# Graph-edge masks as 0 or 1 from VectorE's accumulating tensor_scalar, with the factor -1e30 in TensorE's weights

### What is the reference?

```python
def _L0_gnn_ref(x, adj, W, a, gamma, beta):
    h = (x @ W).reshape(n, heads, head_dim)              # 2048 x 4 x 32
    e = src[:, :, None] + dst.T[None, :, :]
    e = jnp.where(e > 0, e, ALPHA * e)
    mask = adj[:, None, :] > 0
    e = jnp.where(mask, e, NEG_INF)
    attn = jax.nn.softmax(e, axis=-1)
    out = jnp.einsum('nhm,mhd->nhd', attn, h)
...
def _L0_ffn_ref(x, Wq_pk, pk_keys, Wq, keys_table, values_table, Wo):
    kv_scores, indices = _pk(x, Wq_pk, pk_keys)          # 16 of 16384 rows, 8 heads
    k = jnp.einsum('bnhk,bnhkd->bnhd', kv_scores, keys_table[ind])
    v = jnp.einsum('bnhk,bnhkd->bnhd', kv_scores, values_table[ind])
    # then causal attention over q, k, v and a projection
...
x = x + _L0_gnn_ref(_layernorm(x, axis=-1), adj, ...)
x = x + _L0_ffn_ref(_layernorm(x, axis=-1)[None], ...)[0]
x = x + _L1_gnn_ref(_layernorm(x, axis=-1), adj, L1_gnn_H_v)
x = x + _L1_ffn_ref(_layernorm(x, axis=-1)[None], ...)[0]
```

### What was edited?

The two mask operations of VectorE give 1 where there is no edge and 0 elsewhere. The one in the loop over the tiles (15 executions) also writes the sum of each row of the mask to a column of `own_r`, which nobody reads there; the one in the start, for the first tile, has no sum. TensorE multiplies the mask by `hideb`, -1e30 on the diagonal, made once by GpSimd at the start. The new tile `hideb` takes 256 bytes of a partition; `pos_lo`, as large, is now kept in the second half of `keys`, which is written by the next sum only after `pos_lo` was read.

```diff
--- before.py
+++ after.py
@@ -190,6 +190,7 @@
         hits = scratch[:, :].bitcast(BF16)
         ident = sb("ident", [P, P])
         identb = sb("identb", [P, P], BF16)
+        hideb = sb("hideb", [P, P], BF16)
         sel_head = sb("sel_head", [96, GH, P], BF16)
         gamma_b = sb("gamma_b", [P, P])
         beta_b = sb("beta_b", [P, P])
@@ -210,11 +211,11 @@
         top = sb("top", [P, 2, K])
         pos = sb("pos", [P, 2, K], U32)
         pos_hi = sb("pos_hi", [P, 2, K], U32)
-        pos_lo = sb("pos_lo", [P, 2, K], U32)
         placeb = sb("placeb", [P, 2, 2, K], BF16)
         iota16b = sb("iota16b", [P, K], BF16)
         keys = sb("keys", [P, 2, 2, K])
         pos_far = keys[:, :, 0, :]
+        pos_lo = keys[:, :, 1, :].bitcast(U32)
         ranks = place[:, :, :, :].rearrange("p e c n -> p (e c n)").bitcast(BF16)\
             .rearrange("p (e c n b) -> p e c n b", e=2, c=2, b=2)
         top_d = sb("top_d", [P, 2, K])
@@ -764,6 +765,7 @@
             pool.affine_select(out=sel_head[:, :, :], in_=sel_head[:, :, :], compare_op=ALU.not_equal, fill=1.0,
                                base=-32, pattern=[[-1, GH], [0, P]], channel_multiplier=1)
             pool.iota(iota_i[:, :], [[1, P]], base=0, channel_multiplier=0)
+            pool.tensor_scalar(hideb[:, :], ident[:, :], HIDE, None, ALU.mult)
             pool.tensor_copy(identb[:, :], ident[:, :]).then_inc(c_pool, 1)
             pool.wait_ge(c_pool, 3)
             pool.affine_select(out=sel_head[:, :, :], in_=sel_head[:, :, :], compare_op=ALU.not_equal, fill=1.0,
@@ -910,7 +912,7 @@
                     after(pe, fast_used, 2 * m + u - 1)
                     for c in range(2 * u, 2 * u + 2):
                         cols = slice(c * 512, (c + 1) * 512)
-                        pe.matmul(wide[:, cols], identb[:, :], edge_hide[:, cols], start=True, stop=False)
+                        pe.matmul(wide[:, cols], hideb[:, :], edge_hide[:, cols], start=True, stop=False)
                         mm = pe.matmul(wide[:, cols], sel_head[:, m % STEPS, :], dst3[:, cols], start=False, stop=True)
                     mm.then_inc(fast_shown, 1)
 
@@ -1429,7 +1431,7 @@
                                          ALU.subtract, ALU.mult)
             last.then_inc(c_xn, 1)
             dve.wait_ge(c_adj, 16)
-            dve.tensor_scalar(edge_hide, masked_dst, 0.0, HIDE, ALU.is_le, ALU.mult).then_inc(hide_ready, 1)
+            dve.tensor_scalar(edge_hide, masked_dst, 0.0, None, ALU.is_le).then_inc(hide_ready, 1)
             dve.wait_ge(c_h, 1)
             for i in range(2):
                 tiles = 3 - 2 * i
@@ -1846,7 +1848,8 @@
                 if it["hide"] is not None:
 
                     dve.wait_ge(adj_in, 16 * it["hide"])
-                    dve.tensor_scalar(edge_hide, adj_next, 0.0, HIDE, ALU.is_le, ALU.mult).then_inc(hide_ready, 1)
+                    dve.tensor_scalar(edge_hide, adj_next, 0.0, None, ALU.is_le, ALU.add,
+                                      accum_out=own_r[:, 0:1]).then_inc(hide_ready, 1)
                 fetch(it["fetch"][0])
                 if g is not None:
                     close_graph(g)
```

### What does the profiler show before the change?

How to read it: one execution, slowest core, us unless ns; L and a number is a source line. 1 busy time by engine, 2 the same in 40 slices (tenths; PEclk the granted TensorE clock), 3 DMA queues, 4 the chain that set the end, 5 groups by cost and what they waited for, 6 DMA issues and landing times.

```text
span 2995.3 us, 41700 instructions
## 1 busy us (share of the span) xinstructions
PE 2099.3 (70%) x13560; PEld 1375.9 (46%) x13560; DVE 1620.0 (54%) x6397; ACT 1057.7 (35%) x2097; POOL 1982.8 (66%) x2075
## 2 busy tenths in 40 slices
PE   6565656576665757576767868787878877774888
PEld 4443334343343435344544545454556544443443
DVE  3685545546454646464564646565656655245641
ACT  3332323233232424242433424343434423232642
POOL 0377777777777777777777777777777777774000
PEclk8886868678787979797988979898989989796899
DMA  2244444443434343434444443434343343453310
GB/s 63 61 127 139 116 128 124 125 129 117 135 112 139 113 141 112 139 115 130 124 124 128 115 134 114 137 111 142 108 126 106 114 128 113 127 166 104 120 36 7
DMA packets 173064, 348.17 MB, mean 116 GB/s; under 512 B 38928, under 2 KB 94384, under 8 KB 170672
## 3 DMA queue, kind: packets, MB, share of 16 engines
q0 software_dynamic: 98304, 268.57, 31.1%
q1 hardware_dynamic: 71904, 71.71, 7.6%
q10 hardware_dynamic: 2640, 5.24, 0.5%
HBM read 333.83 MB, written 11.53 MB: 115 GB/s over the span
## 4 chain that ended last, share of the span: by engine, by line
POOL 52%; issue 18%; PE 18%; DVE 6%; ACT 4%; DMA 2%; DVEq 1%; SPq 0%; ACTq 0%; POOLq 0%
POOL ring L783 52%; PE acc L859 3%; PE wide L1035 2%; PE acc L435 2%; DMA ring<-in_kv_table,idxT 2%; PE turn L850 2%; PE rowsum L831 1%; PE wide L468 1%; PE wide L475 1%; DVE kv L1487 1%; PE wide L871 1%; PE wide L884 1%; PE turn L429 1%; ACT att_p L1182 1%; ACT att_p L1208 1%
## 5 line engine op out<-in xcount | busy, mean ns | idle before, releaser
L783 POOL DMA_INDIRECT ring<-in_kv_table,idxT x2048 | 1975.3, 964 | 748.3 <-issue 617.1
L831 PE MATMUL rowsum<-ring,w_block 128*32 128x256 f32 x4096 | 366.0, 447 | 488.6 <-DMA ring<-in_kv_table,idxT 474.2
L859 PE MATMUL acc<-kv,pt_sb 128*128 128x128 f32 x3968 | 570.3, 295 | 75.6 <-ACT pt_sb L1146 75.4
L859 PEld LDWEIGHTS acc<-kv,pt_sb 128*128 128x128 f32 x3968 | 515.6, 204 | 121.2 <-ACT pt_sb L1146 120.9
L1146 ACT ACTIVATE pt_sb<-turn 128x512 f32<-128x512 f32 (+3 forms) x544 | 292.2, 559 | 376.5 <-PE turn L850 375.9
L831 PEld LDWEIGHTS rowsum<-ring,w_block 128*32 128x32 f32 x4096 | 94.4, 116 | 702.3 <-DMA ring<-in_kv_table,idxT 517.9
L1035 PE MATMUL wide<-kv,qT 128*128 128x512 f32 (+3 forms) x576 | 269.7, 604 | 104.7 <-DVE gs L1487 90.0
L1487 DVE CUSTOM_DVE_ANT_0 kv<-wide,att_p 128x2048 f32<-128x2048 f32 x56 | 128.3, 2292 | 218.3 <-ACT att_p L1208 207.6
L1035 PEld LDWEIGHTS wide<-kv,qT 128*128 128x128 f32 x576 | 112.6, 213 | 236.2 <-issue 234.9
L1153 ACT ACTIVATE sums_sb<-rowsum 128x256 f32<-128x256 f32 x128 | 48.9, 382 | 464.1 <-PE rowsum L831 463.8
L850 PE MATMUL turn<-ident,kv 128*128 128x128 f32 x1024 | 179.3, 319 | 29.2 <-ACT kv L1169 8.6
(11 more groups left out here) (272 smaller groups left out, 3088.7 us busy)
## 6 DMA issues: line engine op xcount, KB each, us to landing
ring<-in_kv_table,idxT POOLq DMA_INDIRECT x2048
kv<-in_adj SPq DMA_DIRECT2D x27, 1024.0 KB, 5.3
wq_pair<-in_Wq SPq DMA_DIRECT2D x64, 128.0 KB
v_dram<-sums_sb SPq DMA_DIRECT2D x128, 64.0 KB
att_p<-in_Wo SPq DMA_DIRECT2D x16, 512.0 KB, 5.5
kv<-v_dram SPq DMA_DIRECT2D x15, 512.0 KB, 4.0
kv<-in_adj ACTq DMA_DIRECT2D x5, 1024.0 KB, 7.2
x_dram<-x SPq DMA_DIRECT2D x17, 64.0 KB
```

The costliest lines, as they stand in the source:

```text
L783: pool.indirect_dma_start(ring[:, slot, i, :], None, kv_table, bass.IndirectOffsetOnAxis(idxT[:, r % 2, u:u + 1], 0))\
L831: mm = pe.matmul(rowsum[32 * k:32 * k + 32, 0:ROW], w_block[:, at:at + 32], ring[:, slot, k, :], start=(tk == 0), stop=(tk == 3))
L859: mm = pe.matmul(dst, pt_sb[:, q % 2, b * P:(b + 1) * P], rhs(4 * q + b), start=(q + b == 0), stop=(q == len(widths) - 1 and b == widths[q ...
```

### How long did it take before?

| | |
|---|---|
| time, median of 3 runs | 2989.22 us (2985.01 to 2991.91) |
| the profiled execution's own time | 2997.26 us |
| its span in the profile | 2995.3 us |
| PE busy | 2099.3 us (70%), 13,560 instructions |
| DVE busy | 1620.0 us (54%), 6,397 instructions |
| ACT busy | 1057.7 us (35%) |
| POOL busy | 1982.8 us (66%), 2,075 instructions |
| chain that ended last | POOL 52%, issue 18%, PE 18%, DVE 6%, ACT 4%, DMA 2% |
| costliest line of that chain | POOL ring L783, 52% of the span |

### What was predicted before the run?

GpSimd's row fetches were taken to bound the kernel: 2989.2 us, less 10.2 for issues no longer stretched, plus 1.5 for VectorE's longer masks, gave 2980.5, told as 2980 us, 8 in 10 between 2973 and 2988.

### What happened to the run time?

New time over old: 0.997, so close to no change.

| | before | after |
|---|---|---|
| median of 20 runs | 2990.27 us (2985.01 to 2995.73) | 2981.15 us (2975.32 to 2989.29) |
| ratio, 95% interval | | 0.997 (0.9964 to 0.9976) |
| the profiled execution's own time | 2997.26 us | 2979.9 us |
| span in the profile | 2995.3 us | 2978.2 us |

The change made the kernel 9.0 us faster (0.003 x 2990.3; the interval is 7.2 to 10.8 us). The two profiled executions differ by 17 us, since that of before was above all of its 20 timed runs; so the traces are read here term by term, and the size of the gain is taken from the medians.

What follows compares the result with a forecast made beforehand.

Steps and rivals of the forecast that it cites:

- GpSimd paces the kernel and seldom waits: Where masks are made: GpSimd's 2,048 row fetches set the pace, with only 22 waits for TensorE, 20.3 us in sum.
- 14 masks of 15 count, at 0.73 us each, 10.2 us: Loop masks beside fetches: each old mask stretches a GpSimd issue, mean loss 0.73 us; the mask before the first fetch excluded.
- VectorE holds something that GpSimd needs, in its fast form: At the loop's masks: the plain form stretches the GpSimd issue beside it from 0.95 us to 1.41 or 1.95.
- The longer mask gives 1 to 2 us back: Weight blocks for fetched rows, behind the mask on VectorE: up to 15 us more work returns about 1 to 2 us as waits.
- The accumulating form takes at most the 2.29 us of the other accumulating operation: New mask on VectorE: 2,292 ns as upper bound, since the other operation of 2,048 elements reads two inputs.
- The rival, an accumulating form that also holds GpSimd, 3004 us: At 14 masks: GpSimd held for the longer run, about 1.07 us more each, 15 in sum; slower by over 0.2%: 0.04.

### Why was the prediction right, and where one of its terms was misplaced?

**The main cause.** The plain mask ran on VectorE at 0.60 ns an element and held up GpSimd's issue of an indirect DMA (a fetch of table rows) beside it; the accumulating form, which also writes each row's sum and takes 1.11 ns an element, does not. GpSimd's 2,048 issues pace the kernel, so what they lose moves the end. With the plain mask alone put back and all else of the change kept, the gain was gone: 2993.4 us, ratio 1.0006 (0.9997 to 1.0015) to the kernel before, where the change has 0.997 (0.9964 to 0.9976). In the traces the masks stretched issues by 10.6 us in sum before, 10.3 with the plain one put back, and 0 after.

**"GpSimd paces the kernel and seldom waits": right.** It waited 20.3 us for TensorE in 2.6 ms before, and 18.4 after. A stage without slack hands on what is taken from it, and behind the last fetch both kernels took 267.0 us.

**"14 masks of 15 count, at 0.73 us each, 10.2 us": right, 4% low.** The sum over all 14 is 10.6 us, 0.75 each. There was luck in that closeness: the 0.73 was the mean of two masks only, one of them the least hurt, and the 14 lost from 0.46 to 1.01 us each, by where in the issue the mask fell. It is less than a mask's 1.22 us, as the issue gets on with part of its work: with the plain masks made twice in the kernel before, one issue took 2.40 us across both, 1.45 more than its 0.95, and the whole kernel lost 11 us rather than the 17 of 14 more masks.

**"VectorE holds something that GpSimd needs, in its fast form": right, but the fast form isn't the only one.** A mask as slow as the new one (2.29 us) but with two SBUF inputs stretched an issue that started within it to 2.87 us, and the kernel took 3005.2 us, ratio 1.0042. In the kernel before, one and the same accumulating operation stretched an issue to 1.57 us where both its inputs were in SBUF, and left all 105 issues that started within it at 0.95 us or less where one of them was in PSUM; a reduction with one SBUF input, as slow by the element as the new mask, left all 62 issues that started within it under 0.96 us. So a second SBUF input holds GpSimd too, though not in all that the fast form holds: issues that had started 0.06 to 0.42 us ahead of the mask with two inputs took 0.95 to 0.99 us, and such beside the plain one 1.41 to 1.75. What it is that is held no run shows. The Trainium skill (SBUF — State Buffer, Who interferes with whom) has `tensor_scalar` take the shared port pair in a 2-port mode, except in the form that also writes out its accumulator; on that the traces agree, with 1.79 us beside the plain mask and 0.95 beside the accumulating one. The same section holds that a VectorE operation with two SBUF inputs contends only with those GpSimd instructions that read SBUF, and infers that `tensor_tensor` leaves descriptor generation alone. The issues here take their row numbers from the SBUF tile `idxT`, and the traces agree with the first in so far as they were held, 2.87 us; for the inference, they show issues under way left alone (0.95 to 0.99 us) and issues that start within the operation not.

**"The longer mask gives 1 to 2 us back": the size held by luck, the place was wrong.** The prediction put it on the weight blocks for fetched rows, late behind the mask, and set aside the first of the 15 masks because no fetch was running yet. The waits for TensorE that late weight blocks would have caused did not grow (20.3 to 18.4 us). What the traces show to cost is that first mask: it stands ahead of the first tile's normalization in VectorE's queue, on the chain to the first fetch, where 1.30 us became 2.37. With the accumulating mask made four times everywhere, the kernel took 11 us more than with one, and 7.2 us of them lay at this one place. A term left out because it could not gain had still to be looked at for what it could lose.

**"The accumulating form takes at most the 2.29 us of the other accumulating operation": missed slightly.** The main instruction takes 2.28 us, but a second one of 0.08 us reads the sum, 2.36 together. That adds 0.08 us at each mask, too little to be seen in the time.

**The rival, an accumulating form that also holds GpSimd, 3004 us: it fell.** No issue beside such a mask was above 1.0 us, in kernels with one, two or four of them. The mask with two SBUF inputs comes near what that rival described: its stretches sum to 21.4 us, 10.8 more than the plain one's where the rival had 15, and the kernel took 3005.2 us.

**The sum.** 10.6 us gained less 1.07 us at the start is 9.5 us, against 9.0 measured (7.2 to 10.8). The terms left are too small to tell apart: the other 14 masks' additional VectorE time, and the stretches beside other operations, which moved from 25.6 to 22.5 us between two single executions.

### What carries over to other kernels?

Where GpSimd's issues of indirect DMAs pace a kernel, price a VectorE operation by what it does to the issue beside it, not by its own time: with one input and a written sum 2.36 us cost GpSimd nothing, while 1.22 us of the plain form cost it 0.75 us on average. Look at the longest issues in the trace, see which VectorE operations they lie beside, and give those with one input the form with a written sum, and none that brings in a second SBUF input. Do it only where VectorE itself has slack: the copy of such an operation that stands ahead of the paced stage, with no fetch to disturb, is better left in its fast form. That would have kept 1.07 us here, by the two traces; no kernel was run so.

### What did the runs show of the hardware beyond what was expected?

- An operation with two SBUF inputs held an indirect DMA's issue that started within it until it ended: the issue ended 0.81 us after the mask beside the plain form and beside this one, 1.79 us long beside a mask of 1.22 us and 2.87 us beside one of 2.29 us. The two inputs were the same tile.
- An issue that had started 0.06 to 0.42 us ahead of the mask was held by the plain form, until 0.12 us after it (seven of seven, 1.41 to 1.75 us), and not by the form with two inputs (six of six, 0.95 to 0.99 us). So an issue needs what VectorE holds at more than one point, and the two forms don't hold the same.
- With the same accumulating operation, the place of one input made the difference: 0.95 us for the issues beside it with one input in PSUM, 1.57 us with both in SBUF.
- Between two plain masks 0.08 us apart an issue got on as far as one that starts ahead of a mask: it ended 0.11 us after the second mask (425.25 + 2.40 against 426.31 + 1.23), and not 0.81 us, as one does that starts within a single mask. Which of an issue's steps need what VectorE holds wasn't tried.
